# Attention and a routed mixture: the split of the turned exponentials and the value products taken one step later

### What does this kernel compute?

```python
q = _rope(q...); k = _rope(k...)                     # (b, 16, 512, 64)
scores = einsum('bhqd,bhkd->bhqk', q, k) / 8
scores = where(causal, scores, -inf)
probs = softmax(scores, axis=-1)
out = einsum('bhqk,bhkd->bhqd', probs, v)
x = x + out.transpose(0, 2, 1, 3).reshape(b, s, 1024) @ Wo + bo
x = x + experts(layernorm(x))                        # shared expert + one of 8 by argmax
```

### Which lines change?

ScalarE takes the high part of step n in its step n, and not that of step n+1; VectorE does the same with the low part. TensorE multiplies the values of step n-1 at the end of its step n, and the last ones after the last step. The transposes stay where they were. To fit, one normalisation and three pieces of projection work go to another step.

```diff
-SLOT_OF = {QB: 0, OT0: 1, OT1: 2, BACK: 3, LN2: 3, QA: 4, ...}
+SLOT_OF = {QB: 0, OT0: 1, BACK: 2, LN2: 2, OT1: 3, QA: 4, ...}
 # ScalarE, in a step
                         if not (last and j + 2 >= BSTEPS):
                             exp(BSTEPS * b + j + 2, j + 2)
-                        if not (last and j + 1 >= BSTEPS):
-                            pt_high(BSTEPS * b + j + 1, j + 1)
+                        pt_high(BSTEPS * b + j, j)
...
             exp(1, 1)
-            pt_high(0, 0)
 # VectorE, in a step
                         if not (last and j + 3 >= BSTEPS):
                             rowmax(BSTEPS * b + j + 3, j + 3)
-                        if t == 0:
+                        if t == 1:
                             normalise(g - 1, 1)
                         for c in range(2):
                             if t == SLOT_OF[OT0 + c] + 1:
                                 ot_low(g, c, chunk_at(b, hg, OT0 + c, last))
-                        if not (last and j + 1 >= BSTEPS):
-                            pt_low(BSTEPS * b + j + 1, j + 1)
+                        pt_low(BSTEPS * b + j, j)
...
             rowmax(2, 2)
-            pt_low(0, 0)
 # TensorE, at the end of a step
-                        values(n, j, g)
+                        if n > 0:
+                            values(n - 1, j - 1, g if t else g - 1)
...
                 batch(b, b == BATCH - 1)
+            values(BATCH * BSTEPS - 1, BSTEPS - 1, NG * BATCH - 1)
```

More of the change, by code:

```diff
@@ L48 @@
 KA, KB, QA, QB, OT0, OT1, V01, V23, WO, BACK, LNT, LN2, LG = range(13)
-SLOT_OF = {QB: 0, OT0: 1, OT1: 2, BACK: 3, LN2: 3, QA: 4, KA: 5, KB: 6, WO: 7, LNT: 8, LG: 8, V01: 9, V23: 10}
+SLOT_OF = {QB: 0, OT0: 1, BACK: 2, LN2: 2, OT1: 3, QA: 4, KA: 5, KB: 6, WO: 7, LNT: 8, LG: 8, V01: 9, V23: 10}
 FIRST_CHUNKS = 10
```

### Where does the old version spend its time?

The page is one execution under the profiler, slowest core; times in us unless marked ns, Lnnn a source line. Parts: engine busy times, 40 slices in busy tenths (PEclk is TensorE's granted clock), DMA queues, the critical chain, the costliest instruction groups (busy, mean ns, idle before and its releaser), DMA issues. The chain is left out here.

```text
span 963.9 us, 25881 instructions
## 1 busy us (share of the span) xinstructions
PE 857.2 (89%) x8697; PEld 649.5 (67%) x8697; DVE 789.2 (82%) x2143; ACT 731.9 (76%) x1926; POOL 758.3 (79%) x464
## 2 busy tenths in 40 slices
PE   3689999998998999999999999999996689999995
PEld 1456766776676667677666767676674567788884
DVE  3799888988988998898899889888996687666663
ACT  3678888888888888889988888989894456544442
POOL 3599889988988998899889889988899087255554
PEclk9799999999999999999999999999997799999998
DMA  8333333344343334443433333343374223233330
GB/s 276 66 67 68 89 79 88 87 109 93 84 97 75 75 78 107 90 93 78 99 67 68 89 67 80 79 104 82 80 225 158 66 65 105 72 39 43 44 45 8
DMA packets 75008, 84.03 MB, mean 87 GB/s; under 512 B 13312, under 2 KB 61440, under 8 KB 74624
## 3 DMA queue, kind: packets, MB, share of 16 engines
q1 hardware_dynamic: 68240, 78.16, 33.2%
q0 software_dynamic: 6640, 4.22, 3.3%
HBM read 18.39 MB, written 11.70 MB: 31 GB/s over the span
## 5 line engine op out<-in xcount | busy, mean ns | idle before, releaser
L569 ACT ACTIVATE probs<-masked,negmax 128x128 f32<-128x128 f32 (+3 forms) x512 | 286.2, 561 | 69.9 <-DVE negmax L736 68.0
L736 DVE CUSTOM_DVE_ANT_0 masked<-ps_s,causal,exp_down 128x128 f32<-128x128 f32 (+3 forms) x512 | 268.3, 543 | 16.7 <-PE ps_s L994 15.1
L744 DVE TENSOR_TENSOR pt_lo<-ps_pt,pt_hi 128x384 f16<-128x384 f32 (+1 forms) x384 | 229.4, 597 | 54.3 <-ACT pt_hi L578 51.0
L1017 PEld LDWEIGHTS ps_o<-v_parts,pt_hi 128*128 128x128 f16 x2560 | 140.3, 98 | 110.3 <-DVE pt_lo L744 62.4
L994 PE MATMUL ps_s<-stack 128*128 128x128 f16 (+3 forms) x1024 | 203.4, 301 | 4.5 <-DMA stack<-halves 4.2
L578 ACT CAST pt_hi<-ps_pt 128x384 f16<-128x384 f32 (+1 forms) x384 | 193.8, 505 | 14.9 <-PE ps_pt L1003 12.6
L1003 PE MATMUL ps_pt<-ident,probs 128*128 128x128 f32 x1280 | 203.4, 273 | 0.0
L1017 PE MATMUL ps_o<-v_parts,pt_hi 128*128 128x64 f16 x2560 | 164.3, 193 | 34.4 <-DVE pt_lo L744 31.7
L1003 PEld LDWEIGHTS ps_pt<-ident,probs 128*128 128x128 f32 x1280 | 160.5, 141 | 38.1 <-ACT probs L569 1.2
L430 POOL TENSOR_TENSOR rot<-prod 128x1024 f32<-128x1024 f32 x62 | 146.3, 2360 | 49.5 <-issue 47.1
L415 POOL TENSOR_TENSOR prod<-k_half,rope 128x1024 f32<-128x1024 f32 x64 | 149.8, 2365 | 22.7 <-ACT k_half L542 13.4
(11 more groups left out here) (188 smaller groups left out, 1901.1 us busy)
## 6 DMA issues: line engine op xcount, KB each, us to landing
stack<-halves SPq DMA_DIRECT2D x512, 96.0 KB, 2.2
we_raw<-w_experts_dram SPq DMA_DIRECT2D x8, 768.0 KB, 6.6
routed<-zero_row SPq DMA_DIRECT2D x13, 193.5 KB, 3.2
rows<-routed SPq DMA_DIRECT2D x39, 64.5 KB, 1.9
xn<-xn_t SPq DMA_DIRECT2D x9, 256.0 KB, 2.7
xt_all<-xt SPq DMA_DIRECT2D x9, 256.0 KB, 2.7
rope<-rope_dram SPq DMA_DIRECT2D x1, 2048.0 KB, 10.7
xt_raw<-xt_all SPq DMA_DIRECT2D x8, 256.0 KB, 3.0
```

The lines of the kernel that those rows point to most:

```text
L569: last = nc.scalar.activation(probs[u][:, cols], masked[u][:, cols], ACT.Exp, bias=negmax[:, par, i, h:h + 1], scale=-1.0, accum_out=rowsu ...
L736: last = nc.vector.tensor_tensor_reduce(out=masked[u][:, cols], in0=ps_s[:, j % 2, cols], in1=causal[:, SEQ - P * (i + 1):], scale=exp_dow ...
L744: nc.vector.tensor_tensor(pt_lo[u][:, :, :].rearrange("p k q -> p (k q)"), ps_pt[:, j % 2, 0:len(UNITS[u]) * P], pt_hi[u][:, :, :].rearran ...
L1017: last = nc.tensor.matmul(out, pt[:, blk, :], v_parts[:, par, v, k, h * DHEAD:(h + 1) * DHEAD], start=(k == 0 and pt is pt_hi[u] and v == ...
```

### How long did it take before?

| | |
|---|---|
| median of the runs | 965.86 us |
| profiled execution | 965.75 us, span 963.9 us |
| TensorE busy | 857.2 us (89%) |
| VectorE busy | 789.2 us (82%) |
| ScalarE busy | 731.9 us (76%) |
| GpSimd busy | 758.3 us (79%) |

### What happened to the run time?

The kernel now needs 6.6% more time.

The changed kernel takes 1028.78 us (median of 4 runs, 1028.27 to 1029.38) against 965.99 us before on the same chip: a ratio of 1.0657, with a 95% interval of 1.0634 to 1.0679. It is 62.8 us slower. The profiled execution has a span of 1027.6 us.

A forecast was written before the change was run, and what follows sets the result against it. It took TensorE as busy nearly all the time in attention, VectorE and ScalarE close behind. A new wait of 0.7 x 32 = 22 us, plus a little, made 24 us: 990 us, slower, range 955 to 1020 us.

The forecast's parts named there:

- a new tie between scores, maximum, low part and transposes: Attention part: transposes wait for a low part now behind the newest score maximum; allowance shrinks by 0.76 us to 1.8 us.
- the rival, in which VectorE stays ahead by itself and the 31.7 us vanish, for 934 us: VectorE, less held up, never lets the tie bind; 31.7 us vanish, 934 us; faster by over 0.3% had chance 0.18.
- 0.7 us net in one place in each of the 32 groups: Transposes before value products: one 1.1 us wait per head group against 0.38 us lost now, 0.7 x 32 = 22 us.
- the stretch: Trace stretch before the change: transposes at 400.59 would wait for the low part ending at 401.68, 1.1 us.
- steps with little projection work add a little: Attention steps with little projection work were to add a little to the 22 us, for 24 us in all.
- the allowance: Time from scores to next transposes: one 1.8 us step, less 1.30 us for maximum and low part, leaves 0.5 us.
- The products taken late: Value products use a low part a step old, which takes away TensorE's 31.7 us wait before them.

### Why was the prediction right in its direction and wrong in its size?

The main cause of the 62.8 us is VectorE's order; a second, smaller one is the later high part on ScalarE. In the changed kernel the low part of step n stands behind the score maximum of step n+3, and the transposes of step n+2, which reuse the same bank, wait for it. So each step has a tie from the newest scores through the maximum and the low part to the next transposes, and it must fit into one step of TensorE. Two kernels that differ in this order alone, with the high part back at its old place, measured 1004.4 us (low part behind the maximum and the pieces) and 955.4 us (ahead of them): 49.0 us. Of these, 10.9 us come from the pieces standing between maximum and low part, and 38.1 us from the maximum ahead of it (in one step of twelve, also a normalisation ahead of the maximum). The tie can be loosened at its other end as well: with VectorE and ScalarE ordered as in the changed kernel, but the transposes moved behind the value products on TensorE, the kernel took 971.6 us.

- **Forecast: slower, through a new tie between scores, maximum, low part and transposes.** Right. TensorE's wait for the low part moved from the value products (31.7 us before, 1.2 us after) to the transposes (98.1 us).
- **Forecast: the rival, in which VectorE stays ahead by itself and the 31.7 us vanish, for 934 us.** It fell. VectorE can't get ahead, as its next operation is the maximum of scores that TensorE has yet to compute; its wait for scores rose from 15.1 to 65.8 us.
- **Forecast: 0.7 us net in one place in each of the 32 groups, and little besides, 24 us in all.** This is the step that failed. The profile after has 157 waits of the transposes for the low part, 4.9 in a group and not one, of 98.1/157 = 0.62 us each. Before there were 62 waits of 0.51 us. Net that is 66.4 us, or 66.4/32 = 2.1 us a group, three times the term. One wait was shorter than forecast (0.62 us on average, where the stretch gave 1.1 us before the 0.38 us lost already was taken off), so the count is what failed. It was taken from one stretch, and that was not where the time went: the transposes of that step (step 4 of a group), and of the next, to which the change moves the piece ahead of the low part, waited 1.8 + 5.0 = 6.8 us in all.
- **Forecast: steps with little projection work add a little (24 - 22 = 2 us).** This is the term that was sized worst. The transposes that follow such steps (those of steps 0, 3 and 9 of a group) waited 27.9 + 17.7 + 12.4 = 58.0 of the 98.1 us; with the high part alone put back, 25.7 us of that stayed.
- **Why the count was low: the allowance was worked out from a mean step of 1.8 us, which leaves 0.5 us beside maximum and low part.** Steps are not equal. In one without projection work, scores followed scores after 1.0 us, while maximum and low part of 512 columns alone took 0.75 and 0.69 us. Such a step overruns with no extra piece at all; putting the pieces behind the low part, and not between it and the maximum, gave back only 10.9 us.
- **Left out: the high part's own lateness.** On ScalarE it came to stand a step later, behind newer exponentials, and the low part waits for it. That wait is not new (49.1 us in the changed kernel, 51.0 us in the one before), but the transposes now stand behind it; with the high part alone put back it is 0.8 us. With the high part alone put back the kernel took 1004.4 us, so 24.4 us of the 1028.8 us were its share. The prediction had no term for this.
- **The products taken late were counted as 31.7 us saved at most.** With both splits put back and the products still late the kernel took 969.4 us, no gain over the 965.0 us of the kernel before on the same chip: the products of a group's second step then waited 21.7 us for a normalisation of the group before, which the change had moved a step later, behind that step's maximum. With the high part put back and the low part at the head of VectorE's step it took 955.4 us, 9.6 us less than before.

Step by step, the times are 955.4 + 38.1 + 10.9 + 24.4 = 1028.8 us. Each share is the difference of two neighbouring kernels, so they add up whatever the cause; with another order of undoing, the split between the high part and VectorE's order could differ, which wasn't tried. The late products and the moved pieces are in all these kernels, so what each of them costs or saves by itself is not shown; with both in, the fastest kernel was still below the one before.

That only an engine's order moved 49.0 us fits the Trainium skill, "PSUM — Partial Sum Buffer", section "Engine vs sequencer instructions": the queues of ScalarE and VectorE are strictly first in, first out. The trace agrees: in the changed kernel a low part whose high part was done at 417.29 us started at 417.91 us, as the maximum ahead of it (417.24 us, 0.75 us long) was coming to its end.

The Trainium skill, "Perfetto Trace Analysis", section "Optimization Strategy", says that a gap that keeps coming back can mean that buffers are short. The gap here is the 157 waits of the transposes, which write into one of two banks of turned exponentials; whether a third bank would remove it no run here shows.

### What carries over to other kernels?

Taking an operation one step later gives slack to the one who reads its result, but takes it from the one who waits for its buffer: look for the next writer of the same bank, and at what now stands ahead of the operation in its engine's order. An allowance must be checked against the shortest step, not the mean one, and a wait read from one stretch must be counted over a whole round of steps before it is multiplied. To move such an operation later, keep it ahead of the work on the newest data in its engine's order, or move the buffer's next writer back as well.

### What did the runs show that was not expected?

Two engines that each look well used can lose time to each other in turn. With the high part alone put back, VectorE waited 86.2 us for scores and TensorE 64.6 us for low parts in one execution, while both had about the work of before (VectorE was busy for 791.4 us against 789.2 us, TensorE for 859.5 us against 857.2 us). Taking a wait away can also make another grow: there the low part's wait for the high part fell from 49.1 to 0.8 us, and VectorE's wait for scores rose from 65.8 to 86.2 us, with the time 24.4 us shorter. TensorE's granted clock played no part: as a share of full speed its mean was 0.976 in the profiled executions of both kernels, and 1.00 in the attention part of both.
